# Gate weights in the queue of x, cast on ScalarE; the last half-chunk of second weights in two quarters

### What is the reference?

```python
xn = _layernorm(x)                       # x: (4, 4096, 1024)
x + attn(xn) + ffn(xn)

# attn: 8 heads of 128, q and k with rms norm, causal window of 16, alibi bias
y = softmax(q @ k.T * scale + bias) @ v
attn = y @ wo

# ffn: weights merged per batch by a gate over all tokens
h = relu(xn @ gate_w1.T + gate_b1)
g = (h @ gate_w2.T + gate_b2).mean(axis=1)               # (batch, 8)
mW1 = W1 + einsum('be,efh->bfh', g, TW1)                 # TW1: (8, 4096, 1024)
mW2 = W2 + einsum('be,ehf->bhf', g, TW2)                 # TW2: (8, 1024, 4096)
u = gelu(xn @ mW1.T + mb1)
ffn = u @ mW2.T + mb2
```

### What was edited?

The gate weights are loaded as float32 by the queue that loads `x`, four tiles ahead of band 2 and four ahead of band 3, and ScalarE casts each tile to bfloat16 (`gcast`) before TensorE uses it. VectorE applies bands 1 to 3 right after their statistics. In the gate's first batch the transposes of the next one move to later output tiles (`SPOT`), and the `rstd` steps with them (`RSTD`). The loads of the constants move behind the first output tile of batch 1, and those of `wq`, `wk`, `wv` wait for two more normalised tiles. ScalarE's first activations no longer wait for a constant from memory. The last nine items of `ws` become 18 of half the size (`wl`): the last half-chunk of the second weights is merged in two quarters of 1024 columns, and the matmuls of its second quarter follow in a loop of their own.

```diff
+SPOT = ((3, 5, 6, 7), (0, 2, 4, 6))
+RSTD = {(0, 2): 2, (0, 5): 3, (0, 7): 4, (1, 0): 5, (1, 3): 6, (1, 6): 7}
+RSTD.update({(_b, _t): 2 * _b + 4 + _t // 4 for _b in range(2, 6) for _t in (1, 4)})
+RSTD[(6, 1)] = 16
...
-    din("ws", (288, 128, 2048))
+    din("ws", (279, 128, 2048))
+    din("wl", (18, 128, 1024))
...
+    gwf = zf(104, 8192).rearrange("p (o c) -> p o c", c=1024)
...
-    NITEM = 16 + 288
+    NITEM = 16 + 279 + 18
+
+    def merged(j):
+        if j < 279:
+            return 8 * (j // 9) + max(j % 9, 1)
+        return 248 + 8 * ((j - 279) // 9) + max((j - 279) % 9, 1)
...
         for k in range(1, 16):
+            if k in (2, 3):
+                for ot in range(4 * k - 8, 4 * k - 4):
+                    sync.dma_start(out=gwf[:, ot], in_=ap["gw1"][ot]).then_inc(d_gw[ot], 16)
             if k >= 4:
                 sync.wait_ge(v_xn, 2 * (k - 4) + 2)
             sync.dma_start(out=slot(k), in_=ap["x"][k]).then_inc(d_ring[k % 4], 16)
...
-                sync.wait_ge(v_mg, 8 * (j // 9) + max(j % 9, 1))
-            sync.dma_start(out=slot(k), in_=ap["ws"][k - 16]).then_inc(d_ring[k % 4], 16)
-        sync.wait_ge(v_mg, 8 * 31 + 5)
+                sync.wait_ge(v_mg, merged(j))
+            if k < 16 + 279:
+                sync.dma_start(out=slot(k), in_=ap["ws"][k - 16]).then_inc(d_ring[k % 4], 16)
+            else:
+                sync.dma_start(out=slot(k)[:, 0:1024], in_=ap["wl"][k - 16 - 279]
+                               ).then_inc(d_ring[k % 4], 16)
+        sync.wait_ge(v_mg, merged(NITEM - 4 - 16))
         sync.dma_start(out=slot(NITEM), in_=ap["xoT"][7]).then_inc(d_ring[NITEM % 4], 16)
 
     def gpsimd_prog(gpsimd):
-        gpsimd.wait_ge(d_x0[0], 16)
-        for ot in range(8):
-            gpsimd.dma_start(out=gw1[:, ot], in_=ap["gw1"][ot].rearrange("p (k i) -> p k i", i=128)
-                             ).then_inc(d_gw[ot], 16)
         for i, (dst, src) in enumerate(((wq, "wq"), (wk, "wk"), (wv, "wv"))):
-            gpsimd.wait_ge(v_xn, 12 + 6 * i)
+            gpsimd.wait_ge(v_xn, 14 + 6 * i)
...
-        tensor.wait_ge(d_c, 32)
+        tensor.wait_ge(d_id, 16)
...
                 if b == 0:
-                    tensor.wait_ge(d_gw[ot], 16)
+                    tensor.wait_ge(a_gc, ot + 1)
...
-                if ot % 2 == 0 and b < 7:
-                    transposes(4 * (b + 1) + ot // 2)
+                if ot in SPOT[b > 0] and b < 7:
+                    transposes(4 * (b + 1) + SPOT[b > 0].index(ot))
...
-                    for ft in range(16):
+                    for ft in range(8 if k == 15 else 16):
...
-                    if half == 1:
+                    if half == 1 and k < 15:
                         mm.then_inc(t_o, 1)
...
+        tensor.wait_ge(v_mg, 264)
+        for tb in range(4):
+            for ft in range(8, 16):
+                mm = tensor.matmul(bank[4 + tb], m2v[1][:, ft, :],
+                                   u[:, 16 + ft, tb * 512:(tb + 1) * 512], start=False, stop=(ft == 15))
+            mm.then_inc(t_o, 1)
...
         def merge(m):
-            g, e = m // 8, m % 8
-            k = 16 + 9 * g + 1 + e
+            g, e = min(m // 8, 31), m % 8
+            k = 16 + 9 * (m // 8) + 1 + e
+            w = slice(0, 1024) if g == 31 else slice(0, 2048)
...
+            if g == 31:
+                dst = acc[:, w] if e < 7 else m2[1][:, 1024 * (m // 8 - 31):1024 * (m // 8 - 30)]
             vector.scalar_tensor_tensor(
-                dst, slot(k), gbc[:, e:e + 1], slot(k - 1) if e == 0 else acc,
+                dst, slot(k)[:, w], gbc[:, e:e + 1], slot(k - 1)[:, w] if e == 0 else acc[:, w],
...
+        vector.memset(hacc[:, 8:9], 1.0).then_inc(v_one, 1)
         stats(0)
         apply(0)
-        stats(1)
-        for band in range(2, 16):
+        for band in range(1, 4):
+            stats(band)
+            apply(band)
+        stats(4)
+        for band in range(5, 16):
             stats(band)
             apply(band - 1)
...
-        for m in range(PER_IT * (NCH + 1), 256):
+        for m in range(PER_IT * (NCH + 1), 264):
...
+        def gcast(ot):
+            scalar.wait_ge(d_gw[ot], 16)
+            scalar.activation(gw1[:, ot], gwf[:, ot].rearrange("p (k i) -> p k i", i=128),
+                              AF.Copy).then_inc(a_gc, 1)
+
         rstd(0)
         put(0)
         put(1)
         rstd(1)
...
+        gcast(0)
+        gcast(1)
         put(2)
         put(3)
-        rstd(2)
-        rstd(3)
+        gcast(2)
+        gcast(3)
...
+                if b == 0 and ot < 4:
+                    gcast(ot + 4)
+                if b == 1 and ot == 0:
+                    scalar.dma_start(out=cf[:, 12:NCF], in_=ap["cf"][:, 12:NCF]).then_inc(d_c2, 16)
...
```

More of the change, by code:

```diff
@@ L154, in build_program @@
     d_ring = [sem("d_ring%d" % i) for i in range(4)]
-    d_c2 = sem("d_c2")
+    d_c2, d_id, v_one, a_gc = sem("d_c2"), sem("d_id"), sem("v_one"), sem("a_gc")
     d_x0 = [sem("d_x0_%d" % i) for i in range(2)]
@@ L598, in evac @@
                                         op0=ALU.add, op1=ALU.add).then_inc(v_ev, 1)
-        for m in range(PER_IT * (NCH + 1), 256):
+        for m in range(PER_IT * (NCH + 1), 264):
             merge(m)
             k, e = m // 8 - 16, m % 8
-            if k >= 3 and k % 2 == 1 and e in (2, 6):
+            if 3 <= k <= 15 and k % 2 == 1 and e in (2, 6):
                 c = (k - 3) // 2
@@ L612, in scalar_prog @@
         scalar.dma_start(out=cf[:, 0:12], in_=ap["cf"][:, 0:12]).then_inc(d_c, 16)
[L613 to L616, removed]
+        scalar.dma_start(out=ident, in_=ap["cb"][:, 1920:2048]).then_inc(d_id, 16)
+        scalar.wait_ge(v_one, 1)
+        scalar.activation(hacc[:, 0:1], hacc[:, 8:9], AF.Ln)
+        scalar.activation(hacc[:, 1:2], hacc[:, 8:9], AF.Exp)
+        scalar.wait_ge(d_c, 16)
         def rstd(band):
@@ L658, in scalar_prog @@
                 n = 8 * b + ot
[L659 to L662, removed]
+                if (b, ot) in RSTD:
+                    rstd(RSTD[(b, ot)])
                 scalar.wait_ge(t_gm, n + 1)
@@ L665, in scalar_prog @@
                                   accum_out=hacc[:, 8 * ot + b:8 * ot + b + 1]).then_inc(a_gm, 1)
-                if ot % 2 == 0 and b < 7:
-                    put(4 * (b + 1) + ot // 2)
+                if b == 0 and ot < 4:
+                    gcast(ot + 4)
+                if b == 1 and ot == 0:
+                    scalar.dma_start(out=cf[:, 12:NCF], in_=ap["cf"][:, 12:NCF]).then_inc(d_c2, 16)
+                    scalar.dma_start(out=cb[:, 0:1920], in_=ap["cb"][:, 0:1920]).then_inc(d_c2, 16)
+                    scalar.dma_start(out=onesbf, in_=ap["cb"][:, 2048:2176]).then_inc(d_c2, 16)
+                    scalar.dma_start(out=acc[0:WIN, 0:D], in_=ap["xh"]).then_inc(d_c2, 16)
+                if ot in SPOT[b > 0] and b < 7:
+                    put(4 * (b + 1) + SPOT[b > 0].index(ot))
                 if ot == 0 and b == 7:
@@ L848 @@
                   .reshape(8, 128, 1024)),
-        "ws": ct(np.concatenate([s1, s2], axis=0)),
+        "ws": ct(np.concatenate([s1, s2[0:135]], axis=0)),
+        "wl": ct(s2[135:144].reshape(9, 128, 2, 1024).transpose(2, 0, 1, 3).reshape(18, 128, 1024)),
         "cf": ct(np.concatenate([parts[n] for n in CF], axis=1).astype(np.float32)),
```

### What does the profiler show before the change?

The page is one execution under the profiler, slowest core; times in us unless marked ns, Lnnn a source line. Parts: engine busy times, 40 slices in busy tenths (PEclk is TensorE's granted clock), DMA queues, the critical chain, the costliest instruction groups (busy, mean ns, idle before and its releaser), DMA issues.

```text
span 1209.8 us, 15189 instructions; the slowest of 8 cores (1199.7 to 1209.8 us)
## 1 busy us (share of the span) xinstructions
PE 921.3 (76%) x5362; PEld 508.9 (42%) x5362; DVE 799.1 (66%) x680; ACT 366.6 (30%) x947; POOL 19.5 (2%) x34
## 2 busy tenths in 40 slices
PE   2799998888888876999999948664737384757566
PEld 1355567777677763444444413222313131323222
DVE  5454248999999898666666626657466575657573
ACT  2366656666666662534343300000000000000000
POOL 1000000000000000000000000000000000000000
PEclk9899999999999996999999978787868787877878
DMA  8969339979998999999999999999999999999994
GB/s 244 255 163 227 118 93 326 297 264 301 311 299 299 300 303 323 329 314 335 333 341 339 337 307 325 330 316 327 298 347 321 329 294 331 327 329 341 315 333 163
DMA packets 53642, 356.33 MB, mean 295 GB/s; under 512 B 6368, under 2 KB 6528, under 8 KB 14144
## 3 DMA queue, kind: packets, MB, share of 16 engines
q1 hardware_dynamic: 44064, 319.84, 79.1%
q0 software_dynamic: 4144, 18.88, 7.4%
q10 hardware_dynamic: 5360, 16.65, 4.3%
HBM read 353.25 MB, written 12.58 MB: 302 GB/s over the span
## 4 chain that ended last, share of the span: by engine, by line
DMA 46%; PE 27%; DVE 18%; issue 6%; ACT 3%; DVEq 0%; POOL 0%; SPq 0%; ACTq 0%; POOLq 0%
DMA ring_s<-ws 42%; PE bank L408 13%; DVE acc_s L461 11%; PE bank L268 8%; DVE Z_s L552 4%; DMA Z_s<-gw 3%; PE bank L290 2%; ACT Z_s L704 2%; DVE Z_s L461 2%; PE bank L424 1%; PE bank L243 1%; DMA ring_s<-x 1%; DVE nmax_s L531 0%; POOL Z_s L198 0%; DVE Z_s L597 0%
## 5 line engine op out<-in xcount | busy, mean ns | idle before, releaser
L461 DVE SCALAR_TENSOR_TENSOR acc_s<-ring_s,gbc_s,acc_s 128x2048 f32<-128x2048 f32 x192 | 451.2, 2350 | 172.5 <-DMA ring_s<-ws 168.2
L424 PE MATMUL bank<-Z_s 128*128 128x512 bf16 x1024 | 256.4, 417 | 182.0 <-DVE Z_s L461 181.0
L424 PEld LDWEIGHTS bank<-Z_s 128*128 128x128 bf16 x1024 | 106.6, 105 | 331.7 <-issue 233.6
L408 PE MATMUL bank<-xnT_s,Z_s 128*128 128x512 bf16 x1024 | 223.1, 381 | 0.0
L408 PEld LDWEIGHTS bank<-xnT_s,Z_s 128*128 128x128 bf16 x1024 | 100.4, 98 | 122.2 <-issue 2.9
L461 DVE SCALAR_TENSOR_TENSOR acc_s<-ring_s,gbc_s 128x2048 f32<-128x2048 f32 x32 | 75.2, 2350 | 96.1 <-DMA ring_s<-ws 95.6
L290 PE MATMUL bank<-xnT_s,Z_s 128*128 128x208 bf16 (+3 forms) x1280 | 127.8, 262 | 1.2 <-ACT Z_s L683 1.1
L766 ACT ACTIVATE Z_s<-bank,cf_s 128x512 bf16<-128x512 f32 x128 | 87.0, 689 | 122.0 <-PE bank L408 122.0
L290 PEld LDWEIGHTS bank<-xnT_s,Z_s 128*128 128x128 bf16 x1280 | 121.0, 101 | 3.4 <-issue 1.9
L461 DVE SCALAR_TENSOR_TENSOR Z_s<-ring_s,gbc_s,acc_s 128x2048 bf16<-128x2048 f32 x32 | 75.1, 2348 | 11.8 <-DMA ring_s<-ws 9.5
L704 ACT ACTIVATE Z_s<-bank,nmax_s 104x120 bf16<-104x120 f32 (+1 forms) x160 | 55.0, 369 | 77.5 <-DVE nmax_s L531 77.5
(11 more groups left out here) (63 smaller groups left out, 533.6 us busy)
## 6 DMA issues: line engine op xcount, KB each, us to landing
ring_s<-ws SPq DMA_DIRECT2D x288, 1024.0 KB, 10.0
ring_s<-x SPq DMA_DIRECT2D x15, 1024.0 KB, 11.8
xnT_s<-yd POOLq DMA_DIRECT2D x1, 4096.0 KB, 23.6
yd<-Z_s POOLq DMA_DIRECT2D x9, 416.0 KB, 7.8
cb_s<-xoT ACTq DMA_DIRECT2D x7, 512.0 KB, 16.4
Z_s<-xoT ACTq DMA_DIRECT2D x7, 512.0 KB, 11.3
out<-cb_s ACTq DMA_DIRECT2D x7, 512.0 KB, 9.9
out<-Z_s ACTq DMA_DIRECT2D x7, 512.0 KB, 10.1
```

The costliest lines, as they stand in the source:

```text
L408: mm = tensor.matmul(bank[(n + 4) % 8], m1v[g % SLOTS][:, kt, ft * 128:(ft + 1) * 128], xnT3[:, kt, WIN + tb * 512:WIN + (tb + 1) * 512], ...
L424: mm = tensor.matmul(ps, m2v[k % 2][:, ft, :], u[:, 16 * half + ft, tb * 512:(tb + 1) * 512], start=(half == 0 and ft == 0), stop=(half == ...
L461: vector.scalar_tensor_tensor(dst, slot(k), gbc[:, e:e + 1], slot(k - 1) if e == 0 else acc, op0=ALU.mult, op1=ALU.add).then_inc(v_mg, 1)
```

### What were the times without the change?

| | |
|---|---|
| time, median of 3 | 1210.85 us |
| profiled execution | 1211.42 us |
| span of its slowest core | 1209.8 us (cores 1199.7 to 1209.8) |
| TensorE matmul busy | 921.3 us (76%) |
| VectorE busy | 799.1 us (66%) |
| ScalarE busy | 366.6 us (30%) |
| moved by DMA | 356.33 MB, mean 295 GB/s |
| chain that ended last | DMA 46%, PE 27%, DVE 18%, issue 6%, ACT 3% |

### What was expected?

The prediction saw a relay: the gate paid in full, then the weight stream, then TensorE after the last weight. 1210.85 - 14.5 (head) - 7 (tail) = 1189 us, 1182 to 1198 eight times in ten.

### Faster or slower?

New time over old: 0.9843, so faster.

The changed kernel takes 1193.39 us (median of four, 1189.44 to 1195.07) against 1211.12 us (median of four). The ratio of the two is put at 0.9843, 95% interval 0.9812 to 0.9874, which is 19 us of 1211; the two medians lie 17.7 us apart. The profiled execution has a span of 1190.8 us on its slowest core, 19.0 us less than before.

The account below looks back on a forecast made before the run.

Parts of the forecast that it names:

- The gate weights land late because they are converted and share the transfers with x; put into the queue of x by need, they land in time.: Head: gate weights landing with conversion hold the chain until 52.93 us; 8.4 MB in one queue would need 35 us.
- Batch 1 starts at 44 instead of 58.7 us, 14.5 us saved.: Head, gate: after loads, statistics, normalising, transposes and copies, batch 1 starts near 44 instead of 58.7 us, saving 14.5 us.
- What the gate gains reaches the weight stream.: Before the first merge: transfers stand still (1 GB/s) for 15.6 us, so any gate gain passes to the weight stream.
- The tail saves 7 us because TensorE runs through.: End: first-half matmuls are fed from merges ending near 1176, TensorE runs through, ending at 1199 instead of 1206.2 us.
- Half-size loads may still take 10 us.: Last weights: landing in about 10 us with four in flight would stretch 18 loads from some 28 to 45 us.
- the way to a slower kernel: Slow half-size loads, plus x3 holding batch 1 until 58 us: about 1220 us; slower by over 1% given 0.03.

### Why the time was right and the reason for it half wrong

The main cause of the 19 us: the gate ends 11.6 us earlier (mean of the eight cores' first merges, 166.7 to 155.1 us), and 32 instead of 64 matmuls are left behind the last merge, which shortens that stretch by 6.2 us (19.5 to 13.3). Applied alone, the first was worth 10.8 us and the second 5.6. The gate ends earlier not because its weights come unconverted through another queue, but because the constants no longer compete with them and because the work in front of the gate is ordered anew, which also keeps loads of x back. In bold, the forecast's steps in short:

- **The gate weights land late because they are converted and share the transfers with x; put into the queue of x by need, they land in time.** This is the step that failed. The weights did land early, by about 29 us, but that is not what the gate gained by. With the converting loads put back into the changed kernel the time was 1194.12 us (ratio 0.9846, against 0.9843 for the whole change), and the first merge came 1.6 us later, near what one profile each can tell. With the new path alone in the old kernel the ratio was 0.9975 (0.9949 to 1.0002): the weights landed by about 32 instead of 52.7 us, and VectorE, with TensorE behind it, then waited for bands of x that stood behind the weights. Two parts that the prediction did not price carry the gain: 0.9 MB of constants that were loaded beside the gate weights and are not needed until later (moved alone: first merge 5.0 us earlier, ratio 0.9958), and the new order on VectorE and ScalarE (alone: 6.4 us earlier). The order part takes in the normalising of band 1 ahead of the statistics of band 2, the later normalising of bands 2 and 3 with the later transposes, the later loads of attention weights and the earlier first activations; these were not tried one by one.
- What the rows show in its place is bytes ahead of need. Before, TensorE waited for gate weights until 52.93 us on core 3. With late constants alone the last such wait on that core ended at 43.9 us, with the new order alone at 38.2 us, with both at 31.3 us, always through the same converting queue; the eighth tile was used without a wait for it at 47.6, 44.3 and 40.3 us. The last tile landed at 52.7, 47.3, 42.2 and 40.0 us, and until then x and the constants together had moved 11.0, 10.3, 8.3 and 7.4 MB. By the Trainium skill's page "DMA: Bandwidth & Descriptors", section "Queues, rings and completion order", each DMA engine takes turns between the queues that have work; the trace agrees, since gate weights landed earlier when other queues held less. That the order works through the queue of x is read from the trace and not tried by itself: with the new order alone VectorE waited 9.61 us for a step of ScalarE that stands behind the fifth output tile of batch 0, normalised band 3 only at 41.5 us, and band 7 of x was issued at 43.1 instead of 33.4 us.
- **Batch 1 starts at 44 instead of 58.7 us, 14.5 us saved.** The mean saving was 11.6 us, 12.9 us between the two slowest cores. The start was even earlier than forecast, 41.7 us, but 58.7 us was the wrong base: that row is the second and third output tile of batch 1. It must be set against the row at 45.75 us of the changed kernel. The 8.4 MB of x and gate weights had landed by 30.95 us, where the forecast had 35. And one core of the changed kernel gave more than half of the gain back in late bands of x: its first merge started at 162.0 us, 167.5 before.
- **What the gate gains reaches the weight stream.** Right. From first to last merge the cores need 1018.1 us before and 1015.5 us after, and with the gate's start alone, where the first merge came 11.7 us earlier, the ratio was 0.9911, that is 10.8 us.
- **The tail saves 7 us because TensorE runs through.** The size was nearly right (6.2 us in the profiles; with the quarters alone the ratio was 0.9954, that is 5.6 us), the picture was not. TensorE idled 4.76 us before the last quarter. The forecast took the start of the half-chunk before from the old kernel, but in the changed one that half-chunk was ready earlier: on the mean 34.7 us instead of 30.5 us lie between the ends of the last two half-chunks' merges, while the stream up to the first of these is 6.7 us shorter. Half-size items in a ring of four slots mean that less of the last half-chunk is fetched ahead, which fits both numbers but was not tried by itself. So the idle time falls between the quarters.
- What the forecast did not have: the last quarter also ran at a lower clock. Its 32 matmuls took 9.12 us, those of the first quarter 7.07 us; the granted clock was 1.00 (2.4 GHz) in the first quarter, 0.52 (close to 1.2 GHz) in the 4.4 us behind the idle 4.76 us, and 1.00 in the 4.7 us after. The Trainium skill's page "TensorE: Matmul & The Clock Gate", section "Wait — 56ns, not 53.3ns?", gives 215.7 ns per matmul of 512 columns at 2.4 GHz, and the 7.07 us of the first quarter over 32, 221 ns, are within 3% of it.
- **Half-size loads may still take 10 us.** They landed in 6.1 us, against 10.2 us for the full ones, so the way to a slower kernel was not taken.

The forecast of 1189 us was near because a wait that was read rightly (the gate weights end the wait) was removed, if by other means than forecast, and the errors of the terms were small (11.6 us for 14.5, 6.2 for 7). That the parts of the change which the forecast left out did the work of the part that it priced was luck.

### What carries over to other kernels?

When a load lands late, count every byte that is issued before it is needed, in all queues: moving what isn't needed yet and reordering the work that feeds the gate gained here what a new path for the late load did not. Undo the part of a change that its name points to before crediting it; here it was worth 1.6 us of the gate's 11.6, and no difference in the time that the runs can tell. For a tail of dependent work, splitting the last load so that half of the consumer's work lies before the last piece pays nearly that half, less a slow restart if the consumer idles in between.

### What was not expected of the hardware?

How late 4 MB of loads through the converting queue land hangs on what moves beside them: with fewer transfers they had landed at 40.0 instead of 52.7 us, and TensorE used its fifth tile at 33.5 instead of 40.4 us and its eighth at 40.3 instead of 52.9 us on the same core. Cores of one chip with the same program differ: in the changed kernel the first merge started between 152.3 and 162.0 us.
